# Row mask moved from TensorE matmuls into a VectorE add-and-maximum, with regrouped attention steps

### What does this kernel compute?

```python
# causal layer (run twice, added at half weight)
scores = einsum('bhtd,bhsd->bhts', Q, K) * scale
scores = where(tril(ones((Tx, Tx))), scores, finfo.min)
out = einsum('bhts,bhsd->bhtd', softmax(scores, -1), V)
x = x + 0.5 * (merge_heads(out) @ Wp)
# full layer: the same without the mask, with biases on q, k, v and the output
x = x + (merge_heads(softmax(q @ k.T / sqrt(Hd)) @ v) @ wo.T + bo)
```

### Which lines change?

The row mask leaves TensorE: a table of 0 and -1e30 in SBUF is added to the diagonal block by VectorE in a `tensor_tensor_reduce` that also gives the maximum, one instruction per head, while one `tensor_reduce` reads the blocks before the diagonal. Once per group of heads small instructions combine the two maxima. The value projection is cut by pairs of token tiles instead of halves of the heads, so its matmuls have 256 columns instead of 128. Each projection chunk is issued whole in one even step, where it was split over two. ScalarE stores every projected chunk twice (rounded, and in full), and GpSimd forms the low part, which VectorE formed from PSUM. TensorE's order over two steps becomes a group of two pairs, a group of two and a group of four.

```diff
@@ GpSimd
+                        b, e = project_at(step)
+                        if b is not None:
+                            pool.wait_ge(hi_ready, 2 * KC * b + e + 1)
+                            if b > 0:
+                                pool.wait_ge(stacked[e // 2], 192 * b)
+                            pool.tensor_tensor(lo[:, e, :], proj[:, e % 2, :], hi[:, e, :].bitcast(F32),
+                                               ALU.subtract).then_inc(lo_ready, 1)
@@ ScalarE
+                            if 2 * KC * b + e >= 2:
+                                act.wait_ge(lo_ready, 2 * KC * b + e - 1)
                             if causal(b):
+                                act.activation(proj[:, e % 2, :], pb[:, 7, :], ACT.Copy)
                                 act.activation(hi[:, e, :], pb[:, 7, :], ACT.Copy).then_inc(hi_ready, 1)
@@ TensorE
                             last = pe.matmul(pb[:, bank + par, 0:width], qst[rows, b % 2, j, t * P:(t + 1) * P],
-                                             kst[rows, b % 2, j, 0:width], start=True, stop=not causal(b))
-                        if causal(b):
-                            for half, first in ((0, 0), (1, HALF)):
-                                for par in range(2):
-                                    rows = slice(par * HALF, (par + 1) * HALF)
-                                    last = pe.matmul(pb[:, bank + par, t * P + first:(t + 1) * P], ident2[rows, half, :],
-                                                     mask2[rows, half, first:P], start=False, stop=half == 1)
+                                             kst[rows, b % 2, j, 0:width], start=True, stop=True)
...
-                            for t in (2 * part, 2 * part + 1):
+                            for n in range(2):
+                                t = 2 * pair + n
                                 for k in range(KC):
-                                    last = pe.matmul(pb[:, 7, t * P:(t + 1) * P], xnT2[:, b % 2, k, t * P:(t + 1) * P],
-                                                     w[:, k, 2, half * P:(half + 1) * P],
-                                                     start=(k == 0), stop=(k == KC - 1))
+                                    last = pe.matmul(pb[:, 7, n * C:(n + 1) * C], xnT2[:, b % 2, k, t * P:(t + 1) * P],
+                                                     w[:, k, 2, :], start=(k == 0), stop=(k == KC - 1))
...
-                            if k == 0 and e > 0:
-                                pe.wait_ge(lo_ready, 2 * KC * b + e)
+                            else:
+                                pe.wait_ge(hi_ready, 2 * KC * b + e)
...
-                    for step in STEPS_ALL:
+                    for step in DOUBLE_STEPS:
                         unit(step, 0)
                         row(step, 0)
                         misc(step)
+                        turns(step)
                         unit(step, 1)
                         row(step, 1)
-                        turns(step)
                         values(step)
+                        unit(step + 1, 0)
+                        row(step + 1, 0)
+                        unit(step + 1, 1)
+                        row(step + 1, 1)
+                        values(step + 1)
@@ VectorE
-                        dve.tensor_reduce(neg_max[:, g, :, r % 8], pb[:, bank:bank + 2, 0:width], AX_X, ALU.max,
-                                          negate=True).then_inc(row_read, 1)
+                        if not causal(b):
+                            last = dve.tensor_reduce(row_max[:, g, :, r % 8], pb[:, bank:bank + 2, :], AX_X, ALU.max)
+                        else:
+                            if t > 0:
+                                dve.tensor_reduce(before_max[:, g, :, r % 8], pb[:, bank:bank + 2, 0:t * P], AX_X,
+                                                  ALU.max)
+                            for par in range(2):
+                                block = pb[:, bank + par, t * P:(t + 1) * P]
+                                last = dve.tensor_tensor_reduce(block, block, mask_ts[:, :], 1.0, LOWEST, ALU.add,
+                                                                ALU.max, block_max[:, g, par, r % 8:r % 8 + 1])
+                        last.then_inc(row_read, 1)
+
+                    def rows_done(step):
+                        b, g = max_at(step + 1)
+                        if b is None or not causal(b):
+                            return
+                        if b > 0:
+                            dve.wait_ge(max_psum, NG * (b - 1) + g + 1)
+                        dve.drain()
+                        for j2 in range(2):
+                            dve.tensor_copy(row_max[:, g, :, 4 * j2], block_max[:, g, :, 4 * j2])
+                            at = slice(4 * j2 + 1, 4 * j2 + 4)
+                            last = dve.tensor_tensor(row_max[:, g, :, at], before_max[:, g, :, at], block_max[:, g, :, at],
+                                                     ALU.max)
+                        last.then_inc(max_ready, 1)
...
                         row(step, 1)
-                        b, e, part = project_at(step)
-                        if b is not None and part == 1:
-                            dve.wait_ge(hi_ready, 2 * KC * b + e + 1)
-                            if b > 0:
-                                dve.wait_ge(stacked[e // 2], 192 * b)
-                            if causal(b):
-                                dve.tensor_tensor(lo[:, e, :], pb[:, 7, :], hi[:, e, :].bitcast(F32),
-                                                  ALU.subtract).then_inc(lo_ready, 1)
-                            else:
-                                dve.scalar_tensor_tensor(lo[:, e, :], pb[:, 7, :], ...
+                        rows_done(step)
```

More of the change, by code:

```diff
@@ L961, in causal, with causal_before @@
                 return causal_layers[b // NBATCH]
-            def masked_before(b):
-                return 2 * STEPS * sum(causal(n) for n in range(b))
+            def causal_before(b):
+                return sum(causal(n) for n in range(b))
             def batch_at(step, at):
@@ L1002, in out_at, with place @@
                 b, n = divmod(step - 20, STEPS)
-                return (b, n // 2, n % 2) if n < 4 and 0 <= b < NB else (None, None, None)
-            STEPS_ALL = range(-29, STEPS * NB + 26)
+                return (b, n // 2) if n < 4 and n % 2 == 0 and 0 <= b < NB else (None, None)
+            STEPS_ALL = range(-32, STEPS * NB + 26)
+            DOUBLE_STEPS = range(-32, STEPS * NB + 26, 2)
             ring_place = {}
-            for step in STEPS_ALL:
[L1009 to L1014, removed]
-                if max_at(step)[0] is not None:
[L1016 to L1020, removed]
+            def place(*key):
+                ring_place[key] = len(ring_place)
@@ new lines, in place_unit, with place_row @@
+            def place_unit(step, n):
+                if unit_at(step)[0] is not None:
+                    place("unit", step, n)
+            def place_row(step, n):
+                if row_at(step, n)[0] is not None:
+                    place("row", step, n)
+            for step in DOUBLE_STEPS:
+                place_unit(step, 0)
+                place_row(step, 0)
+                if max_at(step)[0] is not None:
+                    place("max", *max_at(step))
+                if batch_at(step, -26) is not None:
+                    place("turn_x", batch_at(step, -26))
+                place_unit(step, 1)
+                place_row(step, 1)
+                place_unit(step + 1, 0)
+                place_row(step + 1, 0)
+                place_unit(step + 1, 1)
+                place_row(step + 1, 1)
@@ L1063, in attention @@
                 block = bc.enter_context(nc.Block())
-                def biased_before(b):
-                    return sum(not causal(n) for n in range(b))
                 @block.gpsimd
@@ L1121, in _ @@
                         for late in range(2):
-                            b = batch_at(step, -27 + late)
+                            b = batch_at(step, -29 + late)
                             if b is not None:
@@ L1201, in _ @@
                         unit(step, 0)
-                        b, half, part = value_at(step)
-                        if b is not None and part == 1:
-                            act.wait_ge(v_psum, 2 * b + half + 1)
-                            act.activation(v_aug[:, :, half * 8:(half + 1) * 8, 0:HD],
-                                           pb[:, 7, :].rearrange("p (s h d) -> p s h d", s=TPB, h=8),
+                        unit(step, 1)
+                        b, pair = value_at(step)
+                        if b is not None:
+                            act.wait_ge(v_psum, 2 * b + pair + 1)
+                            act.activation(v_aug[:, 2 * pair:2 * pair + 2, :, 0:HD],
+                                           pb[:, 7, :].rearrange("p (s h d) -> p s h d", s=2, h=H),
```

(74 more changed lines are left out.)

73 lines of the change are left out of this document (32 added, 41 removed).

### What did one profiled run look like?

One profiled execution on the slowest core, in us unless ns is written; L12 is line 12 of the kernel. 1 busy time (PEld: TensorE's weight loads), 2 busy tenths in 40 slices (PEclk: granted clock), 3 DMA queues, 4 the chain that ended last, 5 costly groups with the idle time before them and its releaser, 6 DMA issues.

```text
span 2143.4 us, 33876 instructions
## 1 busy us (share of the span) xinstructions
PE 1709.3 (80%) x11692; PEld 870.1 (41%) x11693; DVE 1349.8 (63%) x2155; ACT 872.9 (41%) x1356; POOL 707.0 (33%) x1137
## 2 busy tenths in 40 slices
PE   3338239985491389999899999999999999989997
PEld 1136125542371144444444433333333444444444
DVE  6763346757533246666666788888888666666654
ACT  1112012212120024445454466666666645544444
POOL 3637621211476213333334311111111133333333
PEclk9569669997696669999999999999999999999979
DMA  8214300002243354444443334333444444344420
GB/s 291 92 58 143 93 20 0 0 0 79 77 138 92 52 75 61 61 61 62 55 57 56 55 54 61 51 49 52 61 61 61 61 61 70 64 66 67 66 35 22
DMA packets 101709, 141.50 MB, mean 66 GB/s; under 512 B 21291, under 2 KB 58936, under 8 KB 100544
## 3 DMA queue, kind: packets, MB, share of 16 engines
q1 hardware_dynamic: 88992, 119.34, 31.9%
q0 software_dynamic: 9216, 16.82, 2.9%
q10 hardware_dynamic: 3360, 3.48, 0.5%
HBM read 41.49 MB, written 29.36 MB: 33 GB/s over the span
## 4 chain that ended last, share of the span: by engine, by line
PE 37%; SPq 8%; issue 8%; DMA 5%; DVE 4%; ACT 3%; DVEq 2%; POOL 1%; POOLq 0%; ACTq 0%
PE pb L1270 8%; PE pb L1344 8%; PE pb L1386 7%; SPq L1153 6%; PE pb L1286 4%; PE pb L1325 4%; DMA qst<-shift 3%; ACT probs L1197 3%; SPq L1172 2%; PE pb L1309 2%; DVE neg_max L1416 1%; PE pb L1292 1%; DVEq L1429 1%; PE pb L1364 1%; DMA qst<-lo 1%
## 5 line engine op out<-in xcount | busy, mean ns | idle before, releaser
L1416 DVE TENSOR_REDUCE neg_max<-pb 128x2 f32<-128x1024 f32 (+3 forms) x768 | 729.0, 950 | 404.6 <-PE pb L1292 326.0
L1197 ACT ACTIVATE probs<-pb 128x1024 f32<-128x1024 f32 (+3 forms) x768 | 619.3, 809 | 504.9 <-PE pb L1270 501.6
L1095 POOL TENSOR_SCALAR_AFFINE_SELECT probs<-probs 128x256 f32<-128x256 f32 x512 | 207.8, 406 | 573.8 <-ACT probs L1197 571.3
L1270 PE MATMUL pb<-qst,kst 50*128 50x512 f32 (+3 forms) x1536 | 343.5, 445 | 21.5 <-DMA qst<-shift 12.3
L1386 PE MATMUL pb<-probs,v_aug 128*32 128x512 f32 (+3 forms) x3072 | 332.1, 505 | 0.9 <-POOL probs L1095 0.8
L1270 PEld LDWEIGHTS pb<-qst,kst 50*128 50x128 f32 x1536 | 145.1, 186 | 447.3 <-issue 252.2
L1286 PE MATMUL pb<-kst,qst 48*128 48x512 f32 (+3 forms) x1536 | 283.0, 365 | 3.1 <-ACT probs L1197 2.6
L1344 PE MATMUL pb<-xnT,wcau 128*128 128x512 f32 x256 | 152.3, 681 | 38.0 <-DVE lo L1447 36.4
L1286 PEld LDWEIGHTS pb<-kst,qst 48*128 48x128 f32 x1536 | 150.3, 192 | 29.0 <-ACT probs L1197 14.2
L380 POOL DMA_INDIRECT work<-xn_dram,work x128 | 128.4, 1003 | 50.0 <-issue 32.1
L687 PE MATMUL pb<-arena,work 128*128 x512 | 140.2, 400 | 0.3
(11 more groups left out here) (188 smaller groups left out, 1974.0 us busy)
## 6 DMA issues: line engine op xcount, KB each, us to landing
qst<-hi SPq DMA_DIRECT2D x192, 128.0 KB, 4.2
kst<-hi SPq DMA_DIRECT2D x192, 128.0 KB, 5.3
slots_dram<-work SPq DMA_DIRECT2D x128, 128.0 KB
qst<-lo SPq DMA_DIRECT2D x96, 128.0 KB, 5.1
kst<-lo SPq DMA_DIRECT2D x96, 128.0 KB, 6.1
xn_dram<-work SPq DMA_DIRECT2D x16, 512.0 KB, 3.3
arena<-in_ffn_masks SPq DMA_DIRECT2D x8, 1024.0 KB, 7.2
qst<-shift SPq DMA_DIRECT2D x384, 4.0 KB
```

The lines of the kernel that those rows point to most:

```text
L1095: pool.affine_select(out=diagonal, in_=diagonal, compare_op=ALU.is_ge, fill=0.0, base=0, pattern=[[0, 2], [1, P]], channel_multiplier=-1). ...
L1197: act.activation(probs[:, u % TPB, 2 * n:2 * n + 2, 0:width], pb[:, bank:bank + 2, 0:width], ACT.Exp, scale=HD ** -0.5).then_inc(unit_exp, 1)
L1270: last = pe.matmul(pb[:, bank + par, 0:T - q0], kst[rows, b % 2, 2 * g + n, s * P:(s + 1) * P], qst[rows, b % 2, 2 * g + n, q0:T], start=T ...
L1416: dve.tensor_reduce(neg_max[:, g, :, r % 8], pb[:, bank:bank + 2, 0:width], AX_X, ALU.max, negate=True).then_inc(row_read, 1)
```

### How long did it take before?

| | |
|---|---|
| time, median of 3 runs | 2149.01 us (2137.16 to 2155.31) |
| profiled execution: time, span | 2145.09 us, 2143.4 us |
| granted clock, mean over the span | 0.91 |
| first and last row read of the attention begin at | 748.6 us, 2114.8 us |
| PE / PEld busy | 80% / 41% |
| DVE / ACT / POOL busy | 63% / 41% / 33% |
| chain that ended last: PE, SPq, issue, DMA, DVE, ACT | 37%, 8%, 8%, 5%, 4%, 3% |

### What was predicted before the run?

TensorE bound both stretches; in the causal layers the bound would move to VectorE at about 720 us, gaining 63 us, plus perhaps 6 in the full layer: 2080 us predicted, 2025 to 2150 eight times in ten.

### What happened to the run time?

Slower: a run takes 7.3% more time than it did.

The changed kernel took 2304.09 us (median of 4 runs, 2297.64 to 2310.2) against 2147.51 us for the kernel before (4 runs): ratio 1.0732, 95% interval 1.0676 to 1.0788. It is 7% slower, where a gain of 3% was forecast.

The account below looks back on a forecast made before the run.

Parts of the forecast that it names:

- a wait for VectorE's combined maxima: Causal layers, within the slower case: TensorE also waits for the combined maxima, now turned before the step's second pair; no separate size.
- ScalarE and GpSimd ... without setting the pace: ScalarE and GpSimd, half and a third busy, take the second store and the low parts without setting the pace.
- 137.5 us of mask matmuls: Causal layers: these matmuls vanish from TensorE, whose busy time of about 815 us becomes about 680.
- a gain of about 60: Causal layers: with VectorE at 86% busy, 900 us becomes about 837, a gain of 63 us.
- 140 to 200 us more for the reads of the maxima: VectorE, causal layers: a row takes 1090 to 1210 ns, 275 to 400 more, times 512 rows.
- 15 for combining them: VectorE, causal layers: combining the two maxima costs some 15 us.
- 290 to 350 ns: VectorE: one add over 128 columns from PSUM with its maximum, two per row; the add alone about 290 ns.
- one way to a slower kernel: Add-and-maximum takes 450 ns or more, VectorE 850 us; causal layers some 950 us, kernel about 2195; slower by over 1%: 0.12.
- from 815 to about 720 us: Causal layers: the bound moves from TensorE at 815 us to VectorE at about 720, close to TensorE at 680.
- 739 ns each, 47 us: VectorE, causal batches: 64 low parts of 739 ns each leave it, 47 us less.
- 6 us faster: Full layer: fewer value matmuls and no wait on the low part give perhaps 6 us, TensorE being 96% busy.

### Why was the prediction wrong?

**The main cause was not among its terms.** The kernel became 156 us slower, and 133 of them go back to one moved call: TensorE turns the row maxima before the second pair of score blocks of a step instead of after it. With that call alone moved back the changed kernel took 2171 us instead of 2304, and with the old mask in place the same move was worth 137 us (2295 to 2158). The turned maxima occupy one of three bank pairs of PSUM, and in both orders TensorE needs that pair again after two other items. ScalarE frees it last in its step, behind the exponential of the second score block and, in half of the turns, behind two stores of a projected chunk. Turned after the second pair, the maxima find that exponential already under way; turned before it, they wait for its matmuls and for it, and TensorE stood still 95 times in 96, for 107.6 us in all, against 26.6 us with the call moved back. The stops were 1.7 us long in the causal layers where two stores came first, 1.2 with one and 0.7 with none. The prediction spoke of the early turn only as a wait for VectorE's combined maxima; that wait was 6.1 us.

**The step that failed is "ScalarE and GpSimd ... without setting the pace".** The prediction let ScalarE take the second store of each chunk at no cost, argued from its busy share, about half. But what counts is when ScalarE, in its fixed order, comes to the instruction that frees a bank pair. At 49% busy it kept TensorE waiting for 211 us in the attention, against 4 us in the kernel before. Of this the second store has a share: each store ahead of the maxima made the stop behind it about 0.5 us longer, which over 48 turns is some 24 of the 107.6 us (an estimate; the early turn with a single store was not run). No wait of TensorE in the changed kernel is for GpSimd; for GpSimd the step held as far as the waits show.

**TensorE's clock was taken as constant.** The forecast subtracted 137.5 us of mask matmuls from TensorE's busy time. Its busy time in the attention rose from 1287 to 1319 us instead, since the granted clock fell from 0.97 to 0.87. That the stops pull the clock down, and that this costs time, is shown by filling them with matmuls of zeros: 184 us of useless work brought the clock to 0.99 and the time down from 2304 to 2219 us, although the filler was longer than many of the stops. The busy time without the filler was then 1139 us, near the 1150 that the forecast's subtraction gives from 1287: the subtraction was right for a clock that stays up. With the turns late the clock still did not stay up. There the new mask in place of the old one took only 41 us off TensorE's busy time (1294 to 1253), the clock was 0.93 instead of 0.95, and idle time grew by 26 us. That would be a gain of 15 us, but the profile with the old mask is of the longest of its seven executions (2174 us) and that with the new one of the shortest of its four (2159). By the medians the kernel with the new mask was 13 us slower (2158 to 2171), where the forecast had a gain of about 60.

**VectorE was neither the bound nor dearer than forecast.** The prediction had VectorE become the bound, with 140 to 200 us more for the reads of the maxima and 15 for combining them. With the new mask alone VectorE's busy time in the attention rose by 124 us (959 to 1083). An add-and-maximum was priced at 290 to 350 ns. It is an instruction of 309 ns and a read of its accumulator of 141 ns, but these overlap with their neighbours, and from one to the next it took about 225 ns. The Trainium skill, "VectorE: DVE Perf Modes", section "Two Vector instructions with no wait between them", says that an operation which also writes out its accumulator is two instructions; the trace agrees. The prediction named one way to a slower kernel: 450 ns or more for each, VectorE at 850 us in the causal layers and the kernel at 2195 us. That did not happen; that the mask alone gave 2217 us is a nearness by luck, since VectorE had not become the bound.

**The gain of the mask was not there even alone.** The forecast let the bound fall from 815 to about 720 us in the causal layers. That sum also takes the low parts of the projected chunks off VectorE, which the mask alone leaves there; it priced them at 739 ns each, 47 us, which is the full layer's figure, where those of the causal layers took 681 ns, 44 us. With the mask alone on top of the kernel before the causal layers grew by 47 and 28 us. VectorE stood at 71% in a causal stretch, but its longer reads delay what TensorE waits for in program order, above all those low parts: TensorE's waits for VectorE rose from 78 to 128 us. With matmuls of zeros where the mask's had been the clock recovered to 0.96 and the kernel took 2194 us, 52 more than before, and the waits for VectorE were 52 us above those before. Once the low parts were on GpSimd those waits were gone (11 us), but waits for ScalarE had come in their place (110 us with late turns).

**The full layer was forecast 6 us faster and was 81 us slower** (471 to 552). Here the early turn cost 57 us. The other 24 lie in the rest of the regrouping (whole chunks, doubled stores, low parts on GpSimd, wide value matmuls); which of them costs it stays open.

### What carries over to other kernels?

With a short ring of buffers, count for every item how many others are issued before its buffer comes round, and set beside it all that the freeing engine does, in its own order, until it frees it; ScalarE's busy share of about 50% said nothing about that. Do not credit matmuls taken off a TensorE that is 90% busy with their full time before asking whether a stop takes their place and whether the clock stays up; here stops of up to 1.9 us, four in every batch, were enough to undo it. Of a change with several parts, price the order changes as carefully as the arithmetic that moves: here one moved call outweighed all the rest.

### What did the runs show of the hardware?

Useless matmuls made a kernel faster, twice: by 85 us where they filled stops of up to 1.9 us, and by 23 us where 138 us of them were spread over the rows. A stop of 1.7 us at full clock was followed by windows at 0.68 and 0.90, though TensorE was 3.7 to 3.9 of 4 us busy in them; with useless matmuls in that stop the same windows were at 1.00. The busy time of TensorE is no measure of its work either: the changed kernel did 138 us less of mask matmuls than the one before and was busy 32 us longer.
